# One attention layer with a compressed branch: convolution in two groups, output products and the selection moved on TensorE

## The diff under test

In TensorE's list, `turn_probs(1)` and `sims(p, s, 3)` follow `pv(0)` directly, and the convolution of the next pair comes in two groups: positions 0 to 31 ahead of `pv(1)`, and 32 to 63 behind `turn_probs(3)`. `comp_out(1)`, `y(0)` and `y(1)` come directly behind `turn_probs(2)`, ahead of `pv(2)`. The selection stands behind `pv(3)` of the pair before instead of at the start of the pair. Its value part is two matmuls of 64 output rows in place of one of 96 (`sel_v` has a fourth copy). The programs of the other engines are as before, but for that copy.

```diff
-        sel_v = sb("sel_v", [P, 3, 32])
+        sel_v = sb("sel_v", [P, 4, 32])
...
-            link(pool.tensor_copy(out=sel_v[:], in_=sel[:, 32:64].unsqueeze(1).broadcast_to([P, 3, 32])))
+            link(pool.tensor_copy(out=sel_v[:], in_=sel[:, 32:64].unsqueeze(1).broadcast_to([P, 4, 32])))
...
+            def select(p):
+                pe.wait_ge(conv_evac, p + 1)
+                for h in range(2):
+                    pe.matmul(ck_ps[64 * h:64 * h + 64, 16 * h:16 * h + 16], conv_s[:], sel[:, 16 * h:16 * h + 16],
+                              start=True, stop=True, skip_group_check=True)
+                for half in range(2):
+                    last = pe.matmul(p_conv[64 * half:64 * half + 64, 192:256],
+                                     sel_v[:, 2 * half:2 * half + 2].rearrange("p a b -> p (a b)"), conv_s[:],
+                                     start=True, stop=True, skip_group_check=True)
+                last.then_inc(sel_done, 1)
...
-                pe.wait_ge(conv_evac, p + 1)
-
-                for h in range(2):
-                    pe.matmul(ck_ps[64 * h:64 * h + 64, 16 * h:16 * h + 16], conv_s[:], sel[:, 16 * h:16 * h + 16],
-                              start=True, stop=True, skip_group_check=True)
-                pe.matmul(cv_ps, sel_v[:].rearrange("p a b -> p (a b)"), conv_s[:], start=True, stop=True,
-                          skip_group_check=True).then_inc(sel_done, 1)
...
                 pv(0)
+                turn_probs(1)
+                sims(p, s, 3)
                 if prep:
                     pe.wait_ge(bd_ready, p * 4 + 8)
                     pe.wait_ge(bd2_ready, p * 4 + 8)
                     pe.wait_ge(conv_in[nx], (pr.nxt_use + 1) * 64)
                     pe.wait_ge(csim_read, p + 1)
-                    conv(nx, 0, 16)
-                turn_probs(1)
-                sims(p, s, 3)
-                if prep:
-                    conv(nx, 16, 32)
+                    conv(nx, 0, 32)
                 pv(1)
                 turn_probs(2)
-                if prep:
-                    conv(nx, 32, 48)
                 comp_out(1)
-                pv(2)
                 y(0)
                 y(1)
+                pv(2)
                 turn_probs(3)
                 if prep:
-                    conv(nx, 48, CBS).then_inc(conv_done, 1)
+                    conv(nx, 32, CBS).then_inc(conv_done, 1)
                 pv(3)
                 if prep:
+                    select(p + 1)
                     sims(p + 1, nx, 0)
                 y(2)
                 y(3)
...
                 pe.wait_ge(emptied[b], pro(f"q{b}") // 2 + 1)
+            select(0)
             sims(0, 0, 0)
```

## The computation

```python
kb = (k + jnp.tile(k_pos, (1, nc, 1))).reshape(b, H, nc, CBS, DH)
vb = (v + jnp.tile(v_pos, (1, nc, 1))).reshape(b, H, nc, CBS, DH)
ck = jnp.einsum('bhnti,hoit->bhno', kb, kc_w) + kc_b[None, :, None, :]
cv = jnp.einsum('bhnti,hoit->bhno', vb, vc_w) + vc_b[None, :, None, :]
...
csim = jnp.einsum('bhid,bhjd->bhij', q, ck) * SCALE
cattn = jax.nn.softmax(csim, axis=-1)
comp = jnp.einsum('bhij,bhjd->bhid', cattn, cv)
local = local_attention(q, k, v)
out = (cw[..., 0:1] + cw[..., 1:2]) * local + cw[..., 2:3] * comp
return out @ w_out
```

## Where the time went without the edit

| | before |
|---|---|
| time, median of 3 runs | 624.35 us (624.06 to 624.92) |
| the profiled execution: its time, its span | 623.08 us, 621.3 us |
| busy TensorE matmul (PE) | 577.9 us, 93% |
| busy VectorE (DVE) | 437.0 us, 70% |
| busy ScalarE (ACT), GpSimd (POOL) | 304.9 us, 298.5 us |
| granted TensorE clock, mean | 0.964 |
| chain that ended last | PE 72%, DVE 17%, ACT 5%, issue 4% |

### Profiler output for the unedited kernel

The page is one execution under the profiler, slowest core; times in us unless marked ns, Lnnn a source line. Parts: engine busy times, 40 slices in busy tenths (PEclk is TensorE's granted clock), DMA queues, the critical chain, the costliest instruction groups (busy, mean ns, idle before and its releaser), DMA issues.

```text
span 621.3 us, 18930 instructions
## 1 busy us (share of the span) xinstructions
PE 577.9 (93%) x7718; PEld 454.1 (73%) x7718; DVE 437.0 (70%) x1310; ACT 304.9 (49%) x855; POOL 298.5 (48%) x291
## 2 busy tenths in 40 slices
PE   5678988999999999999999999999999999999966
PEld 4466776777777777878787877777777777787744
DVE  5875546778685858585858686767768586858564
ACT  1445413637273646455546455454637363645443
POOL 4670024737363637373645546463737373735222
PEclk8667998999999999999999999999999999999979
DMA  8800058043342516070707070615243342500002
GB/s 296 332 2 0 2 210 360 3 180 130 136 172 94 214 52 257 15 295 3 306 3 305 5 295 13 257 53 203 105 160 150 121 188 76 232 12 1 3 1 68
DMA packets 19670, 82.50 MB, mean 133 GB/s; under 512 B 4736, under 2 KB 8960, under 8 KB 11008
## 3 DMA queue, kind: packets, MB, share of 16 engines
q1 hardware_dynamic: 19584, 81.29, 33.4%
HBM read 80.24 MB, written 1.05 MB: 131 GB/s over the span
## 4 chain that ended last, share of the span: by engine, by line
PE 72%; DVE 17%; ACT 5%; issue 4%; DMA 1%; DVEq 0%; SPq 0%; ACTq 0%
PE bank L448 11%; PE bank L521 10%; PE bank L550 10%; PE bank L567 10%; PE bank L435 9%; PE bank L541 7%; DVE s_neg L966 4%; PE bank L427 3%; PE bank L558 2%; DVE c_g L1037 2%; PE bank L502 2%; PE bank L491 2%; PE bank L606 2%; PE bank L588 1%; ACT pc_T L673 1%
## 5 line engine op out<-in xcount | busy, mean ns | idle before, releaser
L383 POOL TENSOR_TENSOR prob<-prob,rloc 128x512 f32<-128x512 f32 (+1 forms) x128 | 125.2, 988 | 243.1 <-DVE rloc L1001 239.9
L739 ACT ACTIVATE prob<-s_neg,ncol 128x256 f32<-128x256 f32 (+1 forms) x256 | 123.7, 485 | 100.7 <-DVE ncol L966 92.4
L966 DVE CUSTOM_DVE_ANT_0 s_neg<-bank,mask_l 128x256 f32<-128x256 f32 (+1 forms) x256 | 89.0, 402 | 8.9 <-PE bank L521 7.3
L755 ACT COPY turned_o<-bank 128x512 f32<-128x512 f32 (+1 forms) x128 | 64.2, 553 | 61.4 <-PE bank L541 61.4
L435 PE MATMUL bank<-xr_h,pw_h 128*128 128x512 f32 x192 | 79.5, 414 | 5.0 <-DVE xr_l L881 4.0
L1006 DVE TENSOR_TENSOR acc<-acc,bank 128x512 f32<-128x512 f32 x64 | 43.1, 687 | 50.8 <-PE bank L567 50.8
L435 PE MATMUL bank<-xr_l,pw_h 128*128 128x512 f32 x192 | 76.2, 397 | 0.0
L435 PE MATMUL bank<-xr_h,pw_l 128*128 128x512 f32 x192 | 76.0, 396 | 0.0
L448 PE MATMUL bank<-conv_w,kvb 128*32 128x64 f32 x4096 | 71.5, 223 | 2.8 <-issue 2.8
L448 PEld LDWEIGHTS bank<-conv_w,kvb 128*32 128x32 f32 x4096 | 61.6, 111 | 15.8 <-issue 15.8
L541 PE MATMUL bank<-ident,prob 128*128 128x128 f32 x480 | 64.8, 276 | 0.1
(11 more groups left out here) (155 smaller groups left out, 980.7 us busy)
## 6 DMA issues: line engine op xcount, KB each, us to landing
conv_w<-in_conv_dram SPq DMA_DIRECT2D x64, 1024.0 KB, 9.5
proj_w<-in_proj_dram SPq DMA_DIRECT2D x16, 384.0 KB, 3.5
raw<-in_w_dram SPq DMA_DIRECT2D x2, 1024.0 KB, 10.8
out_w<-in_L_attn_w_out_dram SPq DMA_DIRECT2D x16, 128.0 KB, 2.0
acc<-in_L_attn_inp_dram SPq DMA_DIRECT2D x4, 256.0 KB, 3.8
pos_T<-in_pos_dram SPq DMA_DIRECT2D x1, 1024.0 KB, 7.7
out_dram<-acc SPq DMA_DIRECT2D x4, 256.0 KB, 2.2
conv_b<-in_bias_dram SPq DMA_DIRECT2D x16, 16.0 KB, 11.9
```

The source lines that it names most:

```text
L383: pool.tensor_tensor(out=prob[:, b % 4, :, lo:], in0=prob[:, b % 4, :, lo:], in1=rloc[:, b].unsqueeze(2).broadcast_to([P, 2, 2 * W - lo]), ...
L739: act.activation(prob[:, b % 4, h, lo:], s_neg[:, b % 2, h, lo:], ACT.Exp, bias=ncol[:, b, h:h + 1], scale=-1.0, accum_out=lsum[:, b, h:h ...
L755: act.copy(prob_T[:, b % 2, which], src[:, which]).then_inc(pt_evac, 1)
L966: ins = dve.tensor_tensor_reduce(out=s_neg[:, b % 2, h, c0 * W:].rearrange("p (c j) -> p c j", j=W), in0=p_sim[h][:, (b % 2) * 256 + c0 * ...
```

## A guess before measuring

TensorE's list of work plus its waits was taken to set the time: 0.4 + 0.2 + 0.1 = 0.7 us for each of 15 pairs, 10.5 us, less some 2 us. Forecast 632.5 us, range 624 to 637.

## Measured

Change in run time: +1.2%.

| | before | changed |
|---|---|---|
| time, median (lowest to highest), 4 runs each | 624.20 us (623.90 to 624.92) | 631.87 us (629.85 to 632.75) |
| ratio to before, 95% interval | 1 | 1.0116 [1.0095, 1.0137] |
| the profiled execution: its time, its span | 623.08 us, 621.3 us | 632.43 us, 630.7 us |
| busy PE | 577.9 us | 569.8 us |

The kernel is 1.16% slower, 7.7 us. TensorE is busy for 8.1 us less and yet ends later: it waits more.

The account below looks back on a forecast made before the run.

Parts of the forecast that it names:

- The wait ahead of the scores: Ahead of the scores of step 3: TensorE waits about 0.4 us in each pair for VectorE to read step 2.
- The wait ahead of the next projection: At the pair's end, behind the last output product: TensorE waits about 0.2 us for its bank to be emptied.
- The selection's own cost: In the selection, now behind `pv(3)`: its second value matmul adds about 0.1 us in each pair, an estimate.
- The allowance for fewer turns between kinds of work: Over the whole kernel: fewer turns between convolution and other work save some 2 us.
- The rival named for the other side: Convolution matmuls run closer in longer groups, 0.25 us per group saved, no new wait; 617 us; chance of faster 0.18.
- its second condition: For the 617 us case: VectorE's reads come early enough that no new wait opens.

## Review

### Why the prediction was right, and where its sum was not

**The main cause.** The change made the kernel 1.16% slower (624.20 to 631.87 us), and it is the first half of the convolution that did it: with only that half put back, 16 positions ahead of the transposes of step 1 and 16 behind the scores of step 3, and everything else of the change kept, the kernel took 0.9976 [0.9958, 0.9994] of the time before. In the traces that half costs two things. TensorE waits 0.44 us in each pair for VectorE to read the scores of step 2, which the 16 positions had covered: without this wait and with the shorter groups a pair took 0.30 us less, 4.5 us in 15 pairs. And a group of 32 positions, 256 instructions in a row, runs ahead of TensorE's own instruction supply: such stalls took 6.3 us in 14 pairs of the changed kernel, and 0.9 us with the first half put back. How the stalls divide between the halves is not settled: of the seven stops three (3.1 us) were in the first group or just behind it and four (2.2 us) in the second, which was left as it was and yet lost its stops too, and each kernel has one trace.

**The wait ahead of the scores: right.** The prediction was that TensorE would reach the scores of step 3 about 1 us earlier than before, find VectorE still reading, and wait about 0.4 us. It measured 0.44 us in every pair (transposes to scores 1.46 us, 1.02 before). It had also said that VectorE's timing hangs on earlier transposes and not on the convolution, so the wait would not shrink; so it was: the read ended 2.20 us behind the start of `pv(0)` before and 2.21 us behind it in the changed kernel. What holds VectorE there is the addition that makes `kvb`, the convolution's input, 2.66 us just ahead of its reads. Taking the wait away is not enough: where only these scores were moved behind the convolution group, it went and came back as 0.54 us ahead of the product that overwrites VectorE's local output, and the time stayed (1.0135 [1.0109, 1.0162] of before). VectorE owes two replies in that stretch, and each needs work of TensorE ahead of it. Two groups of 16 give that; one of 32 covers one reply only.

**The wait ahead of the next projection: right in kind, larger in size, smaller in effect.** Forecast 0.2 us, measured 0.32 us. With the selection alone put back at the start of the pair (628.39 us) the wait went, but the pair gained only 0.13 us (32.79 to 32.66), since the selection and `pv(3)` then cost 0.15 us more where they stand.

**The selection's own cost: wrong in sign.** The second value matmul was priced at 0.1 us more. The selection fell from 0.42 to 0.33 us. With the new form at the old place it took 0.38 us, so 0.04 us came with the form and 0.05 with the place. The value part alone did grow, by 0.05 us (0.19 to 0.24); the key part shrank by 0.09 (0.23 to 0.14), and the prediction priced only the first. Why the key part shrank is not shown.

**The allowance for fewer turns between kinds of work: far too small.** It was 2 us for the whole kernel. Two groups of 32 take 3.84 us where four of 16 take 4.12, and with the selection and the neighbours a pair loses 0.64 us of work, 9.6 us in 15 pairs. It stood as an allowance without a row, though the trace of before has one: in the prologue, where all 64 positions are one group, 137 matmuls took 2.14 us ahead of a stop, and a group of 16 positions, 64 matmuls, takes 1.10. That is 1.04 us for 73 matmuls, so by an estimate 2.01 us for 128 in one group against 2.13 for two groups of 64 (1.03 + 1.10), about 0.12 us for each group saved, 3.6 us in 15 pairs. The rest of the 9.6 us, in the selection and the neighbours, had no such row. The rival named for the other side, longer groups that run closer together, was in fact true, at 0.14 us for each group saved and not 0.25; its second condition, that no new wait opens, was what failed. The Trainium skill, "TensorEngine Tiling (Array Packing)", section "Key Properties", says that a change of tiling mode drains TensorE. The 0.14 us agree with that; no run here separates the drain from other causes.

**The stalls for instructions: put at nothing.** They took 6.3 us in 14 pairs of the profiled execution. The same row of the prologue shows one in the kernel before, 2.79 us in the midst of the long group, put down to "issue"; the prediction did not use it. That they are the supply of instructions rests on three measurements: every stop of 0.4 us or more in the changed kernel is at the same instruction of a block of 256, and ends 1.4 to 1.5 us behind the landing of a 16,384-byte instruction packet; with 72 instructions more ahead of the first pair the stops moved to other instructions of the pair but stayed at that place in the stream; and with all 64 positions in one group there were 21 of them, 29 us, and the kernel took 661.01 us.

**So the sum was right by two errors that cancel.** It said 0.7 us in 15 pairs, less 2 us, 8.5 us more, and put this at 632.5 us (on the 624.35 us of before it is 632.85); measured 631.87. The waits measured 0.76 us in a pair, about 11 us in 15; the work saved was 9.6 us, not 2, and the selection was part of that; the stalls gave 6.3 us back. That these two errors are nearly equal is luck. The waits were read from the rows; the gain was under-read and the loss to instruction supply not read at all.

What stays open: with the convolution in four groups of 16 at other places no stall was left in the trace, yet its five executions spread from 625.92 to 632.66 us, and what the long ones met, beside a lower mean clock in two of them, is not known. Why the number of stops differs as it does between kernels that keep a group of 32 (6.3 us in the changed kernel, 0.9 to 4.0 us in those with one edit of it) is not known either. Nor is what sets the moment at which a packet of instructions is asked for: for the stops of the changed kernel that was 0.2 to 5 us behind place 193 of the block ahead, and whether a dense group stalls hangs on it.

### What to carry to other kernels

Before a piece of independent work is taken out from between two dependent ones, count the replies of other engines that it covers: two pieces of 1 us at two places cover two, one piece of 2 us covers one. Joining small matmuls into long groups saves the turns between kinds of work (0.14 us a group here), but 256 TensorE instructions in 2 us can outrun their supply; where a profile says "issue" in the midst of a group, count the instructions and see whether the stops share one place. Look through the trace of before for a place where the new order already stands: here the prologue had the long group, with its gain and its stop. A sum that comes out right is no proof of its terms: take the stages' times from both traces and add them up.

### What was not expected of the hardware

- TensorE stopped for 0.4 to 2.2 us in the midst of matmuls with no semaphore pending, always at one place of a block of 256 instructions (in the prologue too, where one took 2.79 us); from the start of the 16,384-byte packet to the restart it took 2.2 to 2.9 us, 1.2 to 1.6 us of it behind the landing.
- A matmul group of 16 positions takes 1.03 us and one of 32 takes 1.92: by these two sizes 0.14 us are paid per group, and the stages beside it change by up to 0.1 us with what stands ahead of them (`pv(3)` 1.02 or 0.92 us).
- The selection with 128 value rows in two matmuls took 0.33 us behind `pv(3)` and 0.38 us behind the output products; with 96 rows in one, 0.42 us there.
